# Attention phase of a transformer layer: weighed sums in one PSUM bank, output projection in its own bank

## The chip, the cores and the metric

The kernel runs on one core of one Trainium2 chip. The metric is the device time of one execution in microseconds (us). The engines are named as the profile names them: PE (TensorE matmuls; PEld its weight loads), DVE (VectorE), ACT (ScalarE), POOL (GpSimd) and SP (SyncE, which issues the DMAs).

## The reference

The input is x of shape 8 x 1024 x 512 in fp32 (8 sequences of 1024 positions). One layer is computed:

```
x = x + LN(attention(LN(x)))          # 16 heads of 32, causal softmax, scale 1/sqrt(512), then @ Wo
x = x + LN(ffn(LN(x)))                # 512 -> 2048 -> 512, with a sine term in the hidden layer
LN(y) = (y - mean(y)) / sqrt(var(y) + 1e-5)
```

The change touches only the attention: scores, softmax, the weighed sum of V, the product with Wo, its LN and the residual x.

## The kernel before

The kernel has three phases, one after the other: QKV, attention, FFN. To keep fp32 accuracy with fp16 matmuls, operands are split in a high and a low fp16 half, and a product is taken as high*high + high*low + low*high.

**Attention** loops over the 8 sequences (the index i), in each over 4 units (u; a unit is a group of 4 heads), and in each unit over 20 slots (k). A slot is one step (c, j): the scores of keys block j (128 keys) against query chunk c (256 queries) for the 4 heads. A step whose block begins in the second half of the chunk is half as wide. The order of all work is written out by slots, and each engine runs through the same slots in its own program order, tied to the others by semaphores. The stage of the first sequence (`FIRST`), the six that follow in a loop (`MIDDLE`), the last (`LAST`) and a `DRAIN` differ only in what they leave out.

In slot k:

- **PE** issues, in four parts, the scores of slot k (`scores`, L742, in two halves into one of the two buffers of `pst`; they wait until the exponentials of slot k-2 are done), the items of the shared ring, and the weighed sums (`weigh`, L761) of slot k-6 (`LAG`). In `weigh` V stands as high and low halves side by side (33 columns each, the 33rd a one for the denominator), so that a head costs two matmuls: prob_hi times 66 columns, prob_lo times 33. The two query blocks t of a chunk have a bank of `acc` each.
- The **shared ring** is the two banks of `pw`. An item (`shared`, L711) waits until the item two before it is released by DVE. Items are 38 score pieces a unit (to find the next unit's row maxima, `piece`), one transpose of the maxima at slot 17 (`max`), four transposes of the outputs (`turn`) and, before the change, the output projection of a query tile (`wo`: 12 matmuls of 512 columns).
- **ACT** does the exponentials of slot k (`exponentials`, L810), rounds those of slot k-1 to prob_hi (`high`, L817) and, two slots after a projection, scales y for its LN (`wo_norm`, L824).
- **POOL** forms prob_lo of slot k-1 (`low`, L926), then, one slot after a projection, four tiny steps of the LN (`wo_small`, L932), and three slots after it the residual (`wo_add`, L946).
- **DVE** reads the ring: a maximum for each piece (L849), two passes for a turn (L883, L885), for a projection the statistics (L891) and a copy to y (L893). It also joins the maxima of the two halves of the keys (L852), adds the two V halves of a finished query block (`sums`, L868: 264 columns to 132), and divides by the denominator (`normalise`, L874 and L876).
- **SP** stores a tile four slots after its projection and loads the x of the tile after the next.

The eight projections of a sequence begin in its last unit: `WO_AT` puts them at slots 10, 14 and 18 of unit 3 and at slots 2, 6, 10, 14 and 18 of unit 0 of the next sequence. These slots are called tile slots below. For the last sequence `WO_AT_LAST` places them closer, and some fall into the drain.

ACT may be at most four slots ahead of POOL (five buffers of prob), and every instruction waits for its turn in its own engine's order: a wait holds all that stands behind it.

Of the kernel before, what the change touches and what calls it, by code (L numbers as in the profile page):

```python
# [24 lines left out]
ALU = mybir.AluOpType  # L25
ACT = mybir.ActivationFunctionType
# [354 lines left out]
WO_AT_LAST = [10, 12, 14, 16, 19, 21, 28, 30]  # L381
WO_SMALL, WO_NORM, WO_ADD, WO_STORE = 1, 2, 3, 4
# [5 lines left out]
class Stage:  # L388
# [25 lines left out]
    def shared_work(self):  # L414

        out = []
        for u, k in self.slots:
# [9 lines left out]
            out += [(u, k, "wo", b, m) for b, m in self.tiles(u, k, 0)]  # L427
# [31 lines left out]
def attention_phase(nc, x, w_o, q_pow2, q_scale, qk_parts, v_parts, x1):  # L459
# [11 lines left out]
    with ctx:  # L471
# [25 lines left out]
        mx2 = sb("mx2", [P, HPG, QT - TPC])  # L497
        nm = sb("nm", [HPG * QT, 2, P], F16)
        osum = sb("osum", [P, TQ, HPG, VF])
# [6 lines left out]
        small = sb("small", [P, YR, 4])  # L506
        half = sb("half", [P, 1])
        eps = sb("eps", [P, 1])
        minus = sb("minus", [P, 1])
# [4 lines left out]
        acc = ps("acc", [P, TQ, CH])  # L514
# [11 lines left out]
        acc_read, rden_done, o_done, oT_hi = sem("acc_read"), sem("rden_done"), sem("o_done"), sem("oT_hi")  # L526
        stats_done, mv_done, small_done = sem("stats_done"), sem("mv_done"), sem("small_done")
        xr_loaded = [sem(f"xr_loaded{b}") for b in range(2)]
        y_norm, y_done = sem("y_norm"), sem("y_done")
# [21 lines left out]
        with nc.Block() as wblock:  # L551
# [61 lines left out]
            def _(pool):  # L613
# [6 lines left out]
                pool.memset(minus[:, :], -1.0)  # L620
# [15 lines left out]
        with nc.Block() as block:  # L636
# [59 lines left out]
            def _(pe):  # L696
# [14 lines left out]
                def shared(i, at, before, what, unit, m, stage):  # L711
# [13 lines left out]
                    elif what == "turn":  # L725
# [3 lines left out]
                    else:  # L729

                        if m % TQ == 0:

                            turn = next((n for n, it in enumerate(stage.work)
                                         if it[2:] == ("turn", UNITS * unit + UNITS - 1, m // TQ)), 0)
                            pe.wait_ge(released, before + turn + 1)
                        terms = [(g, a, w) for g in range(GROUPS) for w, a in PASSES]
                        for j, (g, a, w) in enumerate(terms):
                            last = pe.matmul(pw[:, bank, :], oT[:, a, g, m * P:(m + 1) * P], wo[:, w, g, :],
                                             start=(j == 0), stop=(j == len(terms) - 1))
                    last.then_inc(work_done, 1)  # L740
# [20 lines left out]
                def weigh(i, u, k, t):  # L761
# [10 lines left out]
                    if j == 0:  # L772
                        wait(pe, acc_read, TQ * (NC * v + c - 1) + t + 1)
                    for h in range(HPG):
                        for part, skip in ((prob_hi, 0), (prob_lo, VF)):

                            last = pe.matmul(acc[:, t, h * VH + skip:(h + 1) * VH],  # L779
                                             part[:, k % HR, h, t * P:(t + 1) * P],  # L780
                                             vt[:, b, j, h * VH:(h + 1) * VH - skip],
                                             start=(j == 0 and h == 0 and not skip),
                                             stop=(j == TQ * c + t and h == HPG - 1 and skip > 0))
# [5 lines left out]
                def run(i, stage):  # L789
                    before = work_before(i, stage)  # L790
                    for u, k in stage.slots:
# [4 lines left out]
                        for part in range(PARTS):  # L796
# [4 lines left out]
                            for at, what, unit, m in (items[part:part + 1] if part < PARTS - 1 else items[part:]):  # L801
                                shared(i, at, before, what, unit, m, stage)

# [5 lines left out]
            def _(act):  # L809
# [14 lines left out]
                def wo_norm(i, t):  # L824
                    act.wait_ge(small_done, 4 * (QT * i + t) + 4)
                    act.activation(y[:, t % YR, :], y[:, t % YR, :], ACT.Identity, bias=small[:, t % YR, 3:4],
                                   scale=small[:, t % YR, 1:2]).then_inc(y_norm, 1)

                def run(i, stage):
                    for u, k in stage.slots:  # L830
# [5 lines left out]
                        for b, t in stage.tiles(u, k, WO_NORM):  # L836
                            wo_norm(i + b, t)
# [4 lines left out]
            def _(dve):  # L842
                def maxima(i, at, before, what, unit, m, bank):
                    dve.wait_ge(work_done, before + at + 1)
                    if what == "piece":
                        qt, half_, heads, n = PIECES[m]
                        out = mx2[:, heads[0]:heads[-1] + 1, qt - TPC] if half_ else mx[:, heads[0]:heads[-1] + 1, qt]
# [15 lines left out]
                def sums(i, u, c, t):  # L863

                    dve.wait_ge(pv_done, NS * (UNITS * i + u) + STEPS.index((c, TQ * c + t)) + 1)
                    if t == 0:
                        wait(dve, o_done, NC * (UNITS * i + u) + c)
                    dve.tensor_reduce(osum[:, t], acc[:, t, 0:HPG * VH].rearrange("p (h a f) -> p h f a", a=VP, f=VF),  # L868
                                      AX_X, ALU.add).then_inc(acc_read, 1)

                def normalise(i, u, c):
                    n = NC * (UNITS * i + u) + c
                    dve.wait_ge(acc_read, TQ * (n + 1))
                    dve.reciprocal(rden[:, :, :], osum[:, :, :, HD]).then_inc(rden_done, 1)  # L874
                    dve.wait_ge(rden_done, n + 1)
                    dve.tensor_tensor(o[:, c % 2].rearrange("p t (h f) -> p t h f", f=HD), osum[:, :, :, 0:HD],  # L876
# [11 lines left out]
                def wo_stats(i, t, at, before, bank):  # L888
                    s, n = t % YR, QT * i + t
                    dve.wait_ge(work_done, before + at + 1)  # L890
                    dve.bn_stats(stats[:, s, :], pw[:, bank, :]).then_inc(stats_done, 1)  # L891
# [568 lines left out]
```

## Time and profile before

| | us |
|---|---|
| median of 3 runs | 3631.97 |
| lowest, highest run | 3630.35, 3638.47 |
| the profiled execution, its own time | 3645.58 |
| its span, first to last instruction | 3643.8 |
| attention phase in it, about | 617 to 2190 |

The profiled execution lies 13.6 us above the median and has 1.8 us outside its span. Durations below are from this one execution. The granted clock is PE's, as a share of 2.4 GHz; 0.50 is 1.2 GHz.

The views are read like this. A row of the windows has the stretch and its length, then for PE, PEld, DVE, ACT and POOL the busy us and (xinstructions), then the granted clock, the DMA share and GB/s. A row of the timeline has start, duration, engine, line, tiles, shapes, count and, in brackets, the idle time before it and what ended it; equal instructions in a row are merged. A row of the waits has who waited <- for whom, the us in total, the times and the longest. A row of the groups has line, engine, operation, out<-in, shapes and count, then busy us, mean ns of one, and the idle time before with what ended it.

### The profile page before, as it was taken

What the parts mean: (1) busy time and instruction counts of PE and PEld (TensorE: products, weight loads), DVE (VectorE), ACT (ScalarE), POOL (GpSimd) and SP (SyncE); (2) the same over time, 40 slices, a digit from 0 to 9 for tenths busy, and PEclk for the clock granted to TensorE, in tenths of its full rate; (3) what the DMA queues carried; (4) which work ended last, traced back from release to release, by engine and by line L of the source; (5) the groups of instructions that cost most, each with busy time, mean ns of one, the idle gap of its engine ahead of it and who ended that gap; (6) DMA issues with size and microseconds to landing.
All of it is one profiled execution on the core that took longest, in us unless ns stands there. A gap on an engine that the chain in (4) does not pass through costs nothing. (4 is left out here: it accounts for less than half of the span.)

```text
span 3643.8 us, 69980 instructions
## 1 busy us (share of the span) xinstructions
PE 3210.2 (88%) x25389; PEld 1800.5 (49%) x25389; DVE 2468.9 (68%) x4477; ACT 2125.5 (58%) x2708; POOL 1468.3 (40%) x1087
## 2 busy tenths in 40 slices
PE   6999996888888887888888773999999999999998
PEld 2444442655555565656555541444444444444443
DVE  5444445988878787878788846566666666666665
ACT  2222221977878797969787873445454455445544
POOL 0000001988888898989898880000000000000000
PEclk9999996988898989999999986999999999999999
DMA  3334433122221312222222213001100000000000
GB/s 128 124 120 139 133 108 95 48 60 73 60 74 44 95 49 79 65 64 67 66 66 72 67 36 124 1 24 35 36 24 24 24 24 24 24 24 24 24 24 24
DMA packets 183089, 219.95 MB, mean 60 GB/s; under 512 B 15184, under 2 KB 129936, under 8 KB 182288
## 3 DMA queue, kind: packets, MB, share of 16 engines
q1 hardware_dynamic: 182800, 215.83, 19.0%
q8 instruction: 214, 3.51, 0.4%
q14 instruction: 75, 0.61, 0.1%
HBM read 130.84 MB, written 84.41 MB: 59 GB/s over the span
## 5 line engine op out<-in xcount | busy, mean ns | idle before, releaser
L929 POOL TENSOR_TENSOR a_prob_lo<-a_prob,a_prob_hi 128x1024 f16<-128x1024 f32 (+1 forms) x640 | 1237.7, 1958 | 203.4 <-ACT a_prob_hi L821 202.5
L849 DVE TENSOR_REDUCE a_mx<-a_pw 128x1 f32<-128x512 f32 (+3 forms) x1216 | 755.2, 657 | 142.0 <-PE a_pw L707 102.1
L814 ACT ACTIVATE a_prob<-a_pst,a_lift,a_exp_scale 128x1024 f32<-128x1024 f32 (+1 forms) x640 | 717.0, 1120 | 192.3 <-PE a_pst L756 97.8
L1376 PE MATMUL f_py<-f_w,f_act 128*128 128x512 f16 x3072 | 707.2, 380 | 22.1 <-DVE f_work L1142 12.8
L1366 PE MATMUL f_ph<-f_xT,f_w 128*128 128x512 f16 x3072 | 706.0, 380 | 0.4 <-issue 0.4
L821 ACT ACTIVATE a_prob_hi<-a_prob 128x1024 f16<-128x1024 f32 (+1 forms) x640 | 622.4, 973 | 0.0
L702 PE MATMUL a_pw<-a_kp,a_qp 96*128 96x512 f16 (+3 forms) x1536 | 499.5, 362 | 138.1 <-DVE a_mx L849 101.3
L1097 POOL TENSOR_TENSOR f_ve<-f_mv,f_eps 128x4 f32<-128x4 f32 x32 | 9.0, 282 | 1384.9 <-DVE f_mv L1123 1384.9
L751 PE MATMUL a_pst<-a_qp,a_kp 98*128 98x256 f16 (+1 forms) x2560 | 497.3, 279 | 78.6 <-ACT a_prob L814 55.8
L1314 ACT ACTIVATE f_hidden_work<-f_ph,f_turn,f_fold 128x512 f32<-128x512 f32 x256 | 199.0, 777 | 597.2 <-PE f_ph L1366 596.0
L1376 PEld LDWEIGHTS f_py<-f_w,f_act 128*128 128x128 f16 x3072 | 298.6, 98 | 379.8 <-issue 21.8
L1366 PEld LDWEIGHTS f_ph<-f_xT,f_w 128*128 128x128 f16 x3072 | 300.6, 98 | 364.4 <-issue 4.2
L779 PE MATMUL a_acc<-a_vt,a_prob_hi 128*128 128x66 f16 x4608 | 394.2, 196 | 1.6 <-POOL a_prob_lo L929 1.6
L1169 DVE TENSOR_SCALAR f_hidden_work<-f_hidden_work 128x512 f32<-128x512 f32 x256 | 108.3, 423 | 407.1 <-ACT f_hidden_work L1314 405.0
L779 PE MATMUL a_acc<-a_vt,a_prob_lo 128*128 128x33 f16 x4608 | 379.1, 184 | 0.0
L779 PEld LDWEIGHTS a_acc<-a_vt,a_prob_hi 128*128 128x128 f16 x4608 | 342.5, 102 | 39.4 <-POOL a_prob_lo L929 1.7
L318 PE MATMUL q_pm<-q_xT,q_w 128*128 128x512 f16 x1536 | 340.7, 380 | 6.9 <-DVE q_xT L211 6.9
L779 PEld LDWEIGHTS a_acc<-a_vt,a_prob_lo 128*128 128x128 f16 x4608 | 312.0, 98 | 39.2 <-issue 12.8
L751 PEld LDWEIGHTS a_pst<-a_qp,a_kp 98*128 98x128 f16 x2560 | 206.3, 103 | 155.8 <-ACT a_prob L814 65.2
L702 PEld LDWEIGHTS a_pw<-a_kp,a_qp 96*128 96x128 f16 x1536 | 143.2, 104 | 251.5 <-DVE a_mx L849 161.4
L318 PEld LDWEIGHTS q_pm<-q_xT,q_w 128*128 128x128 f16 x1536 | 150.6, 98 | 182.8 <-DVE q_xT L211 7.3
L273 ACT ACTIVATE q_stage<-q_pm 128x512 f16<-128x512 f32 x128 | 76.4, 597 | 259.4 <-PE q_pm L318 259.4
(174 smaller groups left out, 3934.7 us busy)
## 6 DMA issues: line engine op xcount, KB each, us to landing
qk_parts<-q_stage SPq DMA_DIRECT2D x128, 256.0 KB, 2.1
a_qp<-qk_parts SPq DMA_DIRECT2D x192, 128.0 KB, 2.6
a_kp<-qk_parts SPq DMA_DIRECT2D x192, 128.0 KB, 2.8
v_parts<-q_vstage SPq DMA_DIRECT2D x16, 1056.0 KB, 5.1
a_vt<-v_parts SPq DMA_DIRECT2D x32, 528.0 KB, 4.1
q_x<-in_L_attn_h_dram SPq DMA_DIRECT2D x16, 1024.0 KB, 7.7
a_xr<-in_L_attn_h_dram SPq DMA_DIRECT2D x64, 256.0 KB, 3.2
x<-a_y SPq DMA_DIRECT2D x64, 256.0 KB, 2.1
```

Of the source, the lines that this page charges most:

```text
L318: last = pe.matmul(pm[:, m % BANKS, :], lhs, rhs, start=(j == 0), stop=(j == len(terms) - 1))
L702: last = pe.matmul(pw[:, bank, s * n:(s + 1) * n], qp[b][0:KQ, h, i * P:(i + 1) * P], kp[b][0:KQ, h, half_ * CH:half_ * CH + n], start=(s ...
L751: last = pe.matmul(pst[:, slot, h, off:QC], kp[b][:, h, j * P:(j + 1) * P], qp[b][:, h, c * QC + off:(c + 1) * QC], start=(h == heads[0]), ...
L779: last = pe.matmul(acc[:, t, h * VH + skip:(h + 1) * VH], part[:, k % HR, h, t * P:(t + 1) * P], vt[:, b, j, h * VH:(h + 1) * VH - skip], ...
L814: act.activation(prob[:, k % PR, :, off:QC], pst[:, k % 2, :, off:QC], ACT.Exp, scale=exp_scale[:, :], bias=lift[:, :]).then_inc(exp_done, 1)
L821: act.activation(prob_hi[:, k % HR, :, off:QC], prob[:, k % PR, :, off:QC], ACT.Copy).then_inc(hi_done, 1)
L849: dve.tensor_reduce(out, src, AX_X, ALU.max).then_inc(released, 1)
L929: pool.tensor_tensor(prob_lo[:, k % HR, :, off:QC], prob[:, k % PR, :, off:QC], prob_hi[:, k % HR, :, off:QC], ALU.subtract).then_inc(lo_d ...
L1169: dve.tensor_scalar(whole[:, s, :], arg[:, s, :], ROUND, -ROUND, ALU.add, ALU.add).then_inc(whole_done, 1)
L1314: act.activation(arg[:, s, :], ph[:, bank_of(f), :], ACT.Identity, bias=turn0[:, f:f + 1], scale=fold[:, 0:1]).then_inc(arg_done, 1)
L1366: last = pe.matmul(ph[:, bank_of(f), :], w1s[:, a, k, f * P:(f + 1) * P], xT[:, e, b, k, :], start=(j == 0), stop=(j == len(terms) - 1))
L1376: last = pe.matmul(py[:, t, :], act_r[:, f % AR, b, t * P:(t + 1) * P], w2s[:, a, f, :], start=(f == 0 and j == 0), stop=(f == NF - 1 and ...
```

## The change

Four edits, all in the attention phase.

1. `weigh` writes both V halves onto the same 33 columns: three matmuls of 33 columns a head (prob_hi with V high, prob_hi with V low, prob_lo with V high) where there were two (66 and 33). Both query blocks of a chunk fit in one bank of `acc`. `sums` and its semaphore go; `normalise` reads PSUM. The first weighed sum of a chunk waits for `o_done`, the end of `normalise` of the chunk before, where it waited for `sums` of its own query block.
2. The maxima of the second half of the queries are written side by side into `mx2` and joined by one reduction that reads one SBUF tile (L852 read two).
3. The projection leaves the shared ring and has a bank of its own, `pwo`, which the freed bank of `acc` gives. It stands at the end of its slot, after the weighed sums; it waits until the tile before is out (`y_done`).
4. The LN's end is regrouped: POOL does three tiny steps and no addition; ACT computes mean*rstd - x in place of the scaled y (`shift_x`); DVE gives the output in one pass from PSUM and that (`wo_out`, which stands first in its slot). DVE's copy from PSUM to y goes. The slots move: small 1, ACT's step 1 (before 2), output 2 (before POOL's addition at 3), store 3 (before 4). `WO_AT_LAST` is spaced by three.

The diff, cut to its core:

```
-WO_AT_LAST = [10, 12, 14, 16, 19, 21, 28, 30]
-WO_SMALL, WO_NORM, WO_ADD, WO_STORE = 1, 2, 3, 4
+WO_AT_LAST = [10, 13, 16, 19, 22, 25, 28, 31]
+WO_SMALL, WO_NORM, WO_OUT, WO_STORE = 1, 1, 2, 3
...
-        acc = ps("acc", [P, TQ, CH])
+        acc = ps("acc", [P, CH])
+        pwo = ps("pwo", [P, D])
...
+                def project(i, before, b, t, stage):
+                    n = QT * (i + b) + t
+                    wait(pe, y_done, n)
...
+                    for j, (g, a, w) in enumerate(terms):
+                        last = pe.matmul(pwo[:, :], oT[:, a, g, t * P:(t + 1) * P], wo[:, w, g, :], start=(j == 0),
+                                         stop=(j == len(terms) - 1))
+                    last.then_inc(wo_done, 1)
...
-                    if j == 0:
-                        wait(pe, acc_read, TQ * (NC * v + c - 1) + t + 1)
+                    if j == 0 and t == 0:
+                        wait(pe, o_done, NC * v + c)
                     for h in range(HPG):
-                        for part, skip in ((prob_hi, 0), (prob_lo, VF)):
...
+                        for part, low in ((prob_hi, 0), (prob_hi, VF), (prob_lo, 0)):
+                            col = h * VH + low
+                            last = pe.matmul(acc[:, (t * HPG + h) * VF:(t * HPG + h + 1) * VF],
...
-                def wo_norm(i, t):
-                    act.wait_ge(small_done, 4 * (QT * i + t) + 4)
-                    act.activation(y[:, t % YR, :], y[:, t % YR, :], ACT.Identity, bias=small[:, t % YR, 3:4],
-                                   scale=small[:, t % YR, 1:2]).then_inc(y_norm, 1)
+                def shift_x(i, t):
+                    act.wait_ge(small_done, 3 * (QT * i + t) + 3)
+                    act.wait_ge(xr_loaded[t % 2], 16 * (QT // 2 * i + t // 2 + 1))
+                    act.activation(xr[:, t % 2, :], xr[:, t % 2, :], ACT.Identity, bias=small[:, t % YR, 2:3],
+                                   scale=-1.0).then_inc(x_shifted, 1)
...
-                            dve.tensor_tensor(mx[:, :, TPC:QT], mx[:, :, TPC:QT], mx2[:, :, :], ALU.max
-                                              ).then_inc(max_ready, 1)
+                            dve.tensor_reduce(mx[:, :, TPC:QT], mx2[:, :, :, :], AX_X, ALU.max).then_inc(max_ready, 1)
...
+                def wo_out(i, t):
+                    s, n = t % YR, QT * i + t
+                    dve.wait_ge(x_shifted, n + 1)
+                    wait(dve, y_stored[s], 16 * (QT // YR * i + t // YR))
+                    dve.scalar_tensor_tensor(y[:, s, :], pwo[:, :], small[:, s, 1:2], xr[:, t % 2, :], ALU.mult,
+                                             ALU.subtract
+                                             ).then_inc(y_done, 1)
...
                 def run(i, stage):
                     before = work_before(i, stage)
                     for u, k in stage.slots:
+                        for b, t in stage.tiles(u, k, WO_OUT):
+                            wo_out(i + b, t)
                         for at, what, unit, m in stage.at(u, k):
                             shared(i, at, before, what, unit, m, stage)
...
-                def wo_add(i, t):
...
-                    pool.tensor_tensor(y[:, s, :], y[:, s, :], xr[:, t % 2, :], ALU.add).then_inc(y_done, 1)
```

## Rows read from the trace of the kernel before

**Rows 1.** The page of the profile, its first line.

```profile
span 3643.8 us, 69980 instructions
```

**Rows 2.** Windows: unit 3, then units 0, 1, 2 of the next sequence.

```profile
1728.50:1783.60 55.10, 44.82 (x515) 30.43 (x514) 42.55 (x77) 39.86 (x43) 45.40 (x32) 0.86 0.21 59
1783.60:1839.00 55.40, 47.32 (x574) 31.18 (x573) 41.54 (x88) 41.98 (x45) 46.75 (x45) 0.99 0.25 77
1839.00:1881.50 42.50, 33.76 (x495) 25.03 (x492) 34.77 (x66) 38.47 (x43) 40.83 (x25) 0.96 0.30 88
1881.50:1923.20 41.70, 34.87 (x481) 26.51 (x478) 37.15 (x65) 37.88 (x41) 39.95 (x22) 0.88 0.16 45
```

**Rows 3.** Waits, attention phase: us, times, longest.

```profile
POOL a_prob_lo L929 <- ACT a_prob_hi L821: 202.5, 143, 49.0
PEld a_pw L702 <- DVE a_mx L849: 144.1, 171, 2.6
ACT a_y L826 <- POOL a_small L943: 143.8, 62, 7.9
```

**Rows 4.** Timeline of POOL across one tile.

```profile
1803.90 3.42 POOL L929 TENSOR_TENSOR a_prob_lo<-a_prob,a_prob_hi 128x512 f16<-128x512 f32 x2
1807.28 0.19 POOL L936 TENSOR_TENSOR a_small<-a_mv,a_eps 128x1 f32<-128x1 f32 x1
...
1808.44 0.19 POOL L943 TENSOR_TENSOR a_small<-a_small,a_minus 128x1 f32<-128x1 f32 x1
1808.58 2.12 POOL L929 TENSOR_TENSOR a_prob_lo<-a_prob,a_prob_hi 128x1024 f16<-128x1024 f32 x1
1811.59 2.13 POOL L929 TENSOR_TENSOR a_prob_lo<-a_prob,a_prob_hi 128x1024 f16<-128x1024 f32 x1 [0.89 <-ACT a_prob_hi L821]
1813.68 1.28 POOL L950 TENSOR_TENSOR a_y<-a_y,a_xr 128x512 f32<-128x512 f32 x1
```

**Rows 5.** Timeline of ACT over the same stretch.

```profile
1805.18 1.04 ACT L821 ACTIVATE a_prob_hi<-a_prob 128x1024 f16<-128x1024 f32 x1
1808.66 0.81 ACT L826 ACTIVATE a_y<-a_y,a_small 128x512 f32<-128x512 f32 x1 [2.44 <-POOL a_small L943]
1809.38 1.19 ACT L814 ACTIVATE a_prob<-a_pst,a_lift,a_exp_scale 128x1024 f32<-128x1024 f32 x1
1810.47 1.04 ACT L821 ACTIVATE a_prob_hi<-a_prob 128x1024 f16<-128x1024 f32 x1
...
1820.65 0.81 ACT L826 ACTIVATE a_y<-a_y,a_small 128x512 f32<-128x512 f32 x1 [3.10 <-POOL a_small L943]
```

**Rows 6.** Timeline of PE over the same stretch.

```profile
1809.97 2.76 PE L738 MATMUL a_pw<-a_wo,a_oT 128*128 128x512 f16 x12
1812.57 0.19 PE L779 MATMUL a_acc<-a_vt,a_prob_hi 128*128 128x66 f16 x1
...
1812.63 0.19 PE L779 MATMUL a_acc<-a_vt,a_prob_hi 128*128 128x66 f16 x1
...
1812.80 0.27 PE L751 MATMUL a_pst<-a_qp,a_kp 98*128 98x128 f16 x2
```

**Rows 7.** Groups of DVE, shapes apart, whole span.

```profile
L849 DVE TENSOR_REDUCE a_mx<-a_pw 128x1 f32<-128x512 f32 x768 | 499.5, 684 | 56.1 <-PE a_pw L702 31.2 <-PE a_pw L707 20.9
...
L876 DVE TENSOR_TENSOR a_o<-a_osum,a_rden 128x256 f32<-128x256 f32 x128 | 159.8, 1248 | 4.4
...
L868 DVE TENSOR_REDUCE a_osum<-a_acc 128x132 f32<-128x264 f32 x256 | 107.3, 420 | 12.2 <-PE a_acc L779 12.1
...
L885 DVE TENSOR_TENSOR a_oT<-a_pw,a_oT 128x256 f16<-128x256 f32 x128 | 54.3, 424 | 4.4
...
L852 DVE TENSOR_TENSOR a_mx<-a_mx 128x16 f32<-128x16 f32 x32 | 40.4, 1261 | 1.1
```

**Rows 8.** Windows: an idle stretch of PE, and the next.

```profile
1842.70:1845.90 3.20, 0.00 (x0) 0.00 (x0) 0.40 (x1) 1.45 (x3) 2.58 (x6) 1.00 0.73 191
1846.50:1849.90 3.40, 3.40 (x32) 2.48 (x31) 1.89 (x3) 3.40 (x5) 2.95 (x2) 0.50 0.00 0
```

More of the change, by code:

```diff
@@ L724, in shared @@
                                             ident[:, :])
[L725 removed]
+                    else:
                         pe.wait_ge(o_done, NC * (UNITS * i + unit) + m + 1)
@@ L728, in shared @@
                             last = pe.transpose(pw[:, bank, t * P:(t + 1) * P], o[:, m % 2, t, :], ident[:, :])
[L729 to L739, printed above, removed]
-                    last.then_inc(work_done, 1)
+                    last.then_inc(work_done, 1)
+                def project(i, before, b, t, stage):
+                    n = QT * (i + b) + t
+                    wait(pe, y_done, n)
+                    if t % TQ == 0:
+                        turn = next((n for n, it in enumerate(stage.work)
+                                     if it[2:] == ("turn", UNITS * b + UNITS - 1, t // TQ)), -1)
+                        pe.wait_ge(released, before + turn + 1)
+                    terms = [(g, a, w) for g in range(GROUPS) for w, a in PASSES]
+                    for j, (g, a, w) in enumerate(terms):
+                        last = pe.matmul(pwo[:, :], oT[:, a, g, t * P:(t + 1) * P], wo[:, w, g, :], start=(j == 0),
+                                         stop=(j == len(terms) - 1))
+                    last.then_inc(wo_done, 1)
                 def scores(i, u, k, heads):
@@ L771, in weigh @@
                             pe.wait_ge(v_loaded[b], 16 * (2 * i + u // 2 + 1))
-                    if j == 0:
-                        wait(pe, acc_read, TQ * (NC * v + c - 1) + t + 1)
+                    if j == 0 and t == 0:
+                        wait(pe, o_done, NC * v + c)
                     for h in range(HPG):
-                        for part, skip in ((prob_hi, 0), (prob_lo, VF)):
[L779 to L783, printed above, removed]
+                        for part, low in ((prob_hi, 0), (prob_hi, VF), (prob_lo, 0)):
+                            col = h * VH + low
+                            last = pe.matmul(acc[:, (t * HPG + h) * VF:(t * HPG + h + 1) * VF],
+                                             part[:, k % HR, h, t * P:(t + 1) * P], vt[:, b, j, col:col + VF],
+                                             start=(j == 0 and t == 0 and h == 0 and part is prob_hi and not low),
+                                             stop=(j == TQ * c + t and part is prob_lo), skip_group_check=True)
                     if t == TQ - 1:
@@ L802, in run @@
                                 shared(i, at, before, what, unit, m, stage)
+                        for b, t in stage.tiles(u, k, 0):
+                            project(i, before, b, t, stage)
                 for at, (what, m) in enumerate(AHEAD):
@@ L901, in shared @@
                         turned(i, unit, m, at, before, bank)
-                    elif what == "wo":
-                        wo_stats(i + unit, m, at, before, bank)
                     else:
@@ L912, in run @@
                         e = stage.earlier(u, k, LAG)
-                        if e:
-                            c, j = STEPS[e[1]]
-                            if j >= TQ * c:
-                                sums(i, e[0], c, j - TQ * c)
-                            if e[1] in LAST_OF_C:
-                                normalise(i, e[0], c)
+                        if e and e[1] in LAST_OF_C:
+                            normalise(i, e[0], STEPS[e[1]][0])
+                        for b, t in stage.tiles(u, k, 0):
+                            wo_stats(i + b, t)
                 for at, (what, m) in enumerate(AHEAD):
```

51 lines of the change are left out of this document (16 added, 35 removed).

## The prediction

> **What bounds the kernel now.** The windows of the four units come first. Unit 1 and unit 2 have few or no tile slots and take 42.5 and 41.7 us for 20 slots; units 3 and 0, which hold the eight projections of a sequence, take 55.1 and 55.4 [rows 2]. The busiest engine of unit 2 is POOL, 39.95 of 41.7 us: away from the tiles POOL paces the phase, at about 2.1 us a slot, and ACT, DVE and PE have 4 to 7 us to spare. The tiles cost the rest: 194.7 us for the four units against 4 x 41.7 = 167 is 28 us, 3.5 us a tile.
>
> The waits then say where that is lost: ACT waits 143.8 us, 62 times, for the last tiny LN step of POOL; POOL waits 202.5 us for ACT's prob_hi; PE's weight loads wait 144.1 us in the shared ring for a maximum of DVE [rows 3]. The timeline shows how the first two hang together. ACT ends a prob_hi at 1806.2 and is idle 2.44 us until POOL, behind two prob_lo, has done its LN steps (1807.28 to 1808.63). Then ACT scales y (0.81), takes its next exponential at 1809.38 and the next prob_hi at 1810.47, done at 1811.51 [rows 4, 5]. Meanwhile POOL still has one prob_lo to do, 2.12 us from 1808.58, since the scaling stands two slots after the projection; it is idle for only 0.89 us [rows 4]. From one scaling to the next, four slots, it is 1820.65 - 1808.66 = 12.0 us [rows 5].
>
> **The change, part by part.**
>
> *Weighed sums.* PE gets one matmul more a head and query block, 4,608 in all. Their columns are the same (66 + 33 against 3 x 33), so by columns it is free. But a pair starts every 0.06 us (1812.57, 1812.63) [rows 6], while 99 columns at 2.4 GHz are 0.041: each of the two takes about 28 ns however narrow. I take 28 ns for the third: 4,608 x 0.028 = +129 us of PE time, 4.0 us a unit. The Trainium skill speaks against the edit in the same way ("TensorE: Matmul & The Clock Gate", Back-to-back issue gap): start-to-start of a narrow matmul doesn't fall below about 25 ns; by that figure it would be 115 us, by columns alone 0. In unit 2 PE is busy 34.9 of 41.7 us [rows 2], so the 4 us fit beside POOL there; they lie on the path only where PE does, below.
>
> *DVE.* The sums go: 107.3 us. `normalise` took 1,248 ns for 256 columns from SBUF, where the turn's subtraction, as wide but with a PSUM operand, took 424; I take 424 for it, 128 x 0.82 = -105 us. The join took 1,261 ns for 16 columns; a reduction of 32 I put at 0.15 to 0.42 us, -27 to -35 us [rows 7]. Ends: nothing saved beside the sums, or all 247 us. The Trainium skill ("GPSIMD Engine Reference", Key points) says that POOL contends with those DVE instructions that have two SBUF inputs; both slow ones have two, and after the change neither has, which is why I go by the 424. The output pass replaces the copy, each one 512-wide pass over PSUM like a maximum (684 ns) [rows 7]: 0. DVE is not the pace of a unit (37.15 of 41.7) [rows 2], but it delays PE's ring here and there, so unit 2 has 1.75 us in which POOL isn't busy. With DVE relieved I take 2.0 us a unit; 48 of 80 slots of a sequence are away from tiles, 8 x 2.4 = 19.2 units: -38 us (ends 0 and -48, which leaves POOL's own 39.95).
>
> The new wait of the first weighed sum for `normalise` of the chunk before comes once a chunk. Behind it on PE stand the rest of the slot and the next scores. DVE ends `normalise` about 0.6 us after it ended the last sum, and two halves of scores and two ring items of PE (some 1 us) lie between. I take 0; at 0.4 us each it would be 128 x 0.4 = 51 us of PE time, hidden by POOL away from the tiles.
>
> *POOL.* A tile loses the addition (1.28) and a tiny step (0.27) [rows 4]: 64 x 1.5 = -96 us of work.
>
> *The LN step one slot earlier.* Here I expect the loss. ACT's step for tile slot s now stands in slot s+1, behind prob_hi of slot s, and waits for POOL's tiny steps of the same slot, which stand behind prob_lo of slot s. POOL can't begin that one before prob_hi of slot s ends. So POOL has nothing in hand when its tiny steps are done: it stays idle while ACT shifts, does an exponential and a prob_hi. And DVE's output pass stands first in slot s+2 and waits for ACT; behind it on DVE stand all ring items of slot s+2. PE can take two more items and the first scores of slot s+3, then its ring is full. The scores of the next tile slot, its projection, and the scores after that, on which ACT's next exponential waits, come only afterwards. So nearly everything is one loop, from ACT's step to the next:
>
> - output pass 0.7 and hand-over 0.1; one maximum 0.68 and hand-over 0.1 [rows 7]: 1.6
> - PE: rest of slot s+3 and slot s+4. A full slot is 1,024 columns of scores and about as many of pieces, at 0.216 us per 512 (the 12 matmuls start over 2.60) [rows 6], 24 matmuls of 28 ns and masks, 1.65 us; nearly two of them, with DVE's pace of 0.68 a maximum: 3.3
> - projection 2.6 and the next scores with a piece between them (1,536 columns at the same rate 0.65, and 0.2 for the end of the last) [rows 6]: 3.5
> - exponential 1.09 and prob_hi 1.04 [rows 5]: 2.1
> - prob_lo 2.13 and its hand-over, three tiny steps 1.1 (four took 1.35) [rows 4]: 3.3
> - ACT's step and hand-over 0.85 [rows 5]
>
> The sum is 14.65; every other tile has a half-width exponential in it, -0.2: 14.5 us against 12.0, +2.5 a tile. Some 60 of the 64 tiles stand in full slots: +150 us. Of the drain, where one bank serialises the last tiles, I expect +3.
>
> *PE's clock.* In this loop PE works 4 x 1.65 + 2.6 and about 1 us of hand-overs, 10.2 of 14.5 us; the other 4.3 us are one idle stretch. The trace has such a stretch of 3.4 us (no matmul in 1842.70 to 1845.90, clock 1.00), and from 1846.50 to 1849.90 PE, busy throughout, was granted 0.50 [rows 8]. 3.4 us at 1.2 GHz is 1.7 us of work lost, and here it falls on the loop's PE part; 0.5 of it hides behind DVE's maxima. I take 1.2 us a tile, +72 us (ends: 0, and two such stretches a tile, 204).
>
> **Sum.** -38 + 150 + 3 + 72 = +187 us. The profiled execution has a span of 3643.8 [rows 1] and took 3645.6, so its own time becomes 3833; it lies 13.6 above the median of the runs, so I predict 3632 + 187 = 3819 us.
>
> **Rivals.**
>
> 1. *The loop at full clock.* The stretch is shorter or the clock holds: 3632 + 115 = 3747. For it: unit 0 had 0.99 with five tiles in it [rows 2].
> 2. *Only POOL is drained.* PE gets ahead in spite of DVE's wait, and the period is POOL's: four prob_lo of 2.19 with hand-over, 1.1, and 2.96 idle (from the last tiny step's end to the next prob_hi's end and its hand-over, 1808.63 to 1811.59) [rows 4]: 12.8, +0.8 a tile: 3632 + 48 - 38 = 3642. Against it: DVE's order.
> 3. *PE becomes the pace.* Its 129 us come on top wherever its order is tight: 3761.
> 4. *Faster: POOL's relief decides.* ACT waited for POOL at 62 of 64 tiles already; if the step one slot earlier takes the place of that wait without lengthening it, a tile is 1.5 us cheaper in POOL: -90 - 38, 3504 us. It decides if POOL still has a prob_lo in hand when the tiny steps end, that is if ACT is a slot further ahead than the program order lets it be. The order speaks against it; that POOL is the busiest engine, for it.
>
> **Chances.** Forecast 0.52, rival 1 0.16, rival 2 0.08, rival 3 0.06, rival 4 0.18. The measurement of this kernel can tell about 0.2% (7 us) from no change. Rival 2 lies near that bound and I split it: faster 0.18, same 0.04, slower 0.78. The range runs from 3640, which takes in rivals 1 to 3, to 3900, near which the clock's larger price leads; outside stay rival 4 and a small rest. The forecast's own range is 3740 to 3900.
>
> **What the profile after would show.** ACT's step waits 3.3 us or more for POOL at nearly every tile, and POOL's wait for prob_hi grows from 202 us by about 130. The period is 14 to 16 us; unit 0 takes 65 or more, unit 2 about 40. PE has an idle stretch near 4 us a tile and 0.50 behind it. `normalise` is near 424 ns, the third matmul starts 28 ns after the second. The forecast is wrong if the period stays near 12 us, or if POOL starts a prob_lo right behind its tiny steps.

## The result and the profile after

The changed kernel takes 3815.4 us in the median of 4 runs (3811.4 to 3826.3), the kernel before 3633.6: a ratio of 1.050, 95% interval 1.048 to 1.053. It is slower by 5.0%; the prediction was 3819 us. The page of the profiled execution:

```profile
span 3817.5 us, 78439 instructions
...
PE 3297.1 (86%) x29997; PEld 1900.7 (50%) x29997; DVE 2247.4 (59%) x4221; ACT 2123.4 (56%) x2708; POOL 1363.9 (36%) x958
```

PE has 4,608 matmuls more, DVE is 221.5 us and POOL 104.4 us less busy, and the span is 173.7 us longer than before [rows 1]. The windows of the same four units, 3, 0, 1 and 2, answer to [rows 2]:

```profile
1616.60:1676.10 59.50, 45.23 (x670) 32.38 (x668) 33.03 (x69) 40.74 (x44) 44.84 (x31) 0.87 0.21 62
1676.10:1756.80 80.70, 57.49 (x709) 38.74 (x707) 37.96 (x77) 42.51 (x45) 43.04 (x35) 0.80 0.21 60
1756.80:1797.70 40.90, 36.10 (x645) 28.53 (x646) 31.23 (x60) 37.65 (x41) 34.70 (x19) 0.93 0.21 62
1797.70:1835.00 37.30, 34.41 (x615) 27.15 (x612) 28.36 (x57) 37.30 (x41) 37.30 (x21) 0.95 0.20 56
```

Units 1 and 2 are faster than before (40.9 and 37.3 us where they were 42.5 and 41.7), the two units with tiles much slower (59.5 and 80.7 where they were 55.1 and 55.4). The clock in unit 0 fell from 0.99 to 0.80. The waits over the attention phase answer to [rows 3]:

```profile
POOL a_prob_lo L926 <- ACT a_prob_hi L820: 463.4, 210, 49.9
DVE a_y L893 <- ACT a_xr L826: 264.0, 64, 6.4
ACT a_xr L826 <- POOL a_small L937: 232.3, 64, 9.2
...
PEld a_pw L699 <- DVE a_mx L850: 191.9, 81, 5.1
```

ACT's wait for the tiny steps went from 143.8 to 232.3 us. New is DVE's, 264.0 us for ACT's `shift_x`; POOL's wait for prob_hi went from 202.5 to 463.4. Now one tile of unit 0, on four engines. ACT:

```profile
1702.75 1.04 ACT L820 ACTIVATE a_prob_hi<-a_prob 128x1024 f16<-128x1024 f32 x1
1707.16 0.72 ACT L826 ACTIVATE a_xr<-a_xr,a_small 128x512 f32<-128x512 f32 x1 [3.37 <-POOL a_small L937]
1707.79 1.19 ACT L813 ACTIVATE a_prob<-a_pst,a_lift,a_exp_scale 128x1024 f32<-128x1024 f32 x1
...
1718.97 0.78 ACT L813 ACTIVATE a_prob<-a_pst,a_lift,a_exp_scale 128x512 f32<-128x512 f32 x1 [2.15 <-PE a_pst L755]
1719.65 1.05 ACT L820 ACTIVATE a_prob_hi<-a_prob 128x1024 f16<-128x1024 f32 x1
1723.98 0.72 ACT L826 ACTIVATE a_xr<-a_xr,a_small 128x512 f32<-128x512 f32 x1 [3.28 <-POOL a_small L937]
```

POOL over the same stretch:

```profile
1703.87 2.13 POOL L926 TENSOR_TENSOR a_prob_lo<-a_prob,a_prob_hi 128x1024 f16<-128x1024 f32 x1 [3.16 <-ACT a_prob_hi L820]
1705.95 0.19 POOL L933 TENSOR_TENSOR a_small<-a_mv,a_eps 128x1 f32<-128x1 f32 x1
...
1706.85 0.19 POOL L937 TENSOR_TENSOR a_small<-a_mv,a_small 128x1 f32<-128x1 f32 x1
1710.00 2.13 POOL L926 TENSOR_TENSOR a_prob_lo<-a_prob,a_prob_hi 128x1024 f16<-128x1024 f32 x1 [2.96 <-ACT a_prob_hi L820]
```

DVE:

```profile
1708.01 0.75 DVE L893 SCALAR_TENSOR_TENSOR a_y<-a_pwo,a_small,a_xr 128x512 f32<-128x512 f32 x1 [3.41 <-ACT a_xr L826]
1708.68 1.28 DVE L850 TENSOR_REDUCE a_mx<-a_pw 128x1 f32<-128x512 f32 x2
```

And PE:

```profile
1705.28 0.38 PE L750 MATMUL a_pst<-a_qp,a_kp 98*128 98x256 f16 x2
1709.42 0.61 PE L699 MATMUL a_pw<-a_kp,a_qp 96*128 96x256 f16 x2 [3.76 <-DVE a_mx L850]
...
1715.51 2.75 PE L737 MATMUL a_pwo<-a_wo,a_oT 128*128 128x512 f16 x12
1718.10 0.28 PE L750 MATMUL a_pst<-a_qp,a_kp 98*128 98x128 f16 x2
```

Read them as one chain. ACT ends a prob_hi at 1703.79; POOL does its prob_lo (2.13) and the three tiny steps until 1707.04; ACT, idle for 3.37 us, does its step until 1707.88. Only then DVE, idle 3.41 us, gives the output and reads a maximum; only then PE, idle 3.76 us, gets on, at 1709.42. POOL meanwhile is idle 2.96 us: it has no prob_lo in hand, where it had one in [rows 4]. PE reaches the next projection at 1715.51, the scores behind it release the exponential at 1718.97, and so to the next step of ACT at 1723.98: 16.8 us, where [rows 5] has 12.0. The windows of this stretch, with PE's clock:

```profile
1705.70:1709.40 3.70, 0.00 (x0) 0.00 (x0) 1.39 (x3) 2.24 (x3) 1.19 (x4) 0.84 0.00 0
1709.40:1712.80 3.40, 3.38 (x38) 2.67 (x39) 2.63 (x4) 2.62 (x3) 2.13 (x1) 0.50 0.50 156
1712.80:1716.20 3.40, 3.40 (x39) 2.25 (x38) 2.23 (x5) 1.58 (x3) 2.12 (x1) 0.67 0.01 3
```

PE, idle through the first, works through the second at 0.50 (1.2 GHz) and part of the third.

The smaller prices, from the groups by shape, from the join's line (minimum, median, maximum) and from PE's timeline:

```profile
L869 DVE TENSOR_TENSOR a_o<-a_acc,a_rden 128x256 f32<-128x256 f32 x128 | 54.3, 424 | 4.4
...
L893 DVE SCALAR_TENSOR_TENSOR a_y<-a_pwo,a_small,a_xr 128x512 f32<-128x512 f32 x64 | 48.0, 750 | 264.0 <-ACT a_xr L826 264.0
```

```profile
L853 DVE TENSOR_REDUCE a_mx<-a_mx x32: 185/186/188, 622.3 to 2260.7; 128x16 f32<-128x32 f32 x32
```

```profile
1719.12 0.18 PE L777 MATMUL a_acc<-a_vt,a_prob_lo 128*128 128x33 f16 x1
1719.15 0.20 PE L777 MATMUL a_acc<-a_vt,a_prob_hi 128*128 128x33 f16 x2
1719.20 0.18 PE L777 MATMUL a_acc<-a_vt,a_prob_lo 128*128 128x33 f16 x1
```

`normalise` takes 424 ns (1,248 in [rows 7]), the join 186 ns (1,261). From the prob_lo matmul of one head to that of the next, three matmuls on, it is 0.08 us (1719.12 to 1719.20), where two took 0.06 [rows 6].

### The profile page after: what moved, and what is told of

It is laid out like the page before. It is cut to its first block and busy times, and to the rows that moved or that the text cites. A ratio compares the mean times of both kernels' runs of the same rounds, so it can differ in the third digit from the quotient of the medians.

```text
span 3817.5 us, 78439 instructions
## 1 busy us (share of the span) xinstructions
PE 3297.1 (86%) x29997; PEld 1900.7 (50%) x29997; DVE 2247.4 (59%) x4221; ACT 2123.4 (56%) x2708; POOL 1363.9 (36%) x958
## 5 line engine op out<-in xcount | busy, mean ns | idle before, releaser
L926 POOL TENSOR_TENSOR a_prob_lo<-a_prob,a_prob_hi 128x1024 f16<-128x1024 f32 (+1 forms) x640 | 1221.5, 1948 | 464.1 <-ACT a_prob_hi L820 463.4
L813 ACT ACTIVATE a_prob<-a_pst,a_lift,a_exp_scale 128x1024 f32<-128x1024 f32 (+1 forms) x640 | 745.6, 1165 | 281.9 <-PE a_pst L755 151.4
L1362 PE MATMUL f_py<-f_w,f_act 128*128 128x512 f16 x3072 | 707.2, 380 | 21.0 <-DVE f_work L1128 12.8
L820 ACT ACTIVATE a_prob_hi<-a_prob 128x1024 f16<-128x1024 f32 (+1 forms) x640 | 650.2, 1016 | 0.0
L777 PEld LDWEIGHTS a_acc<-a_vt,a_prob_hi 128*128 128x128 f16 x9216 | 443.0, 99 | 110.6 <-DVE a_o L869 33.1
L777 PE MATMUL a_acc<-a_vt,a_prob_hi 128*128 128x33 f16 x9216 | 469.0, 181 | 20.2 <-DVE a_o L869 20.2
L777 PE MATMUL a_acc<-a_vt,a_prob_lo 128*128 128x33 f16 x4608 | 439.5, 179 | 0.0
L777 PEld LDWEIGHTS a_acc<-a_vt,a_prob_lo 128*128 128x128 f16 x4608 | 371.2, 97 | 0.0
L737 PE MATMUL a_pwo<-a_wo,a_oT 128*128 128x512 f16 x768 | 206.2, 425 | 27.0 <-DVE a_y L893 22.6
```

The costliest lines, as they stand in the source:

```text
L737: last = pe.matmul(pwo[:, :], oT[:, a, g, t * P:(t + 1) * P], wo[:, w, g, :], start=(j == 0), stop=(j == len(terms) - 1))
L777: last = pe.matmul(acc[:, (t * HPG + h) * VF:(t * HPG + h + 1) * VF], part[:, k % HR, h, t * P:(t + 1) * P], vt[:, b, j, col:col + VF], st ...
L813: act.activation(prob[:, k % PR, :, off:QC], pst[:, k % 2, :, off:QC], ACT.Exp, scale=exp_scale[:, :], bias=lift[:, :]).then_inc(exp_done, 1)
L820: act.activation(prob_hi[:, k % HR, :, off:QC], prob[:, k % PR, :, off:QC], ACT.Copy).then_inc(hi_done, 1)
L926: pool.tensor_tensor(prob_lo[:, k % HR, :, off:QC], prob[:, k % PR, :, off:QC], prob_hi[:, k % HR, :, off:QC], ALU.subtract).then_inc(lo_d ...
L1362: last = pe.matmul(py[:, t, :], act_r[:, f % AR, b, t * P:(t + 1) * P], w2s[:, a, f, :], start=(f == 0 and j == 0), stop=(f == NF - 1 and ...
```

## The experiments

All times are medians; ratios, with their 95% intervals, are to the kernel before, which ran between the other kernels. It was measured anew beside each group of runs and had 3633.6, 3629.6, 3628.0 and 3622.6 us, so differences in us between kernels of different groups are uncertain by some us. "Period" is the mean interval between two steps of ACT, over the seven intervals of each of the first seven sequences, read off the timeline: 11.85 us before, 15.9 after.

### The step of ACT one slot later

```
-WO_SMALL, WO_NORM, WO_OUT, WO_STORE = 1, 1, 2, 3
+WO_SMALL, WO_NORM, WO_OUT, WO_STORE = 1, 2, 3, 4
```

> The changed kernel with ACT's step one slot later (slot 2 after the projection, as before the change), the output pass in slot 3 and the store in slot 4; everything else stays. Theory (ACT's step in slot 1 drains POOL and closes the loop over DVE, PE and the projection): the period from one ACT step to the next falls from 16.0 to 10.8 to 11.5 us, since POOL now has a prob_lo in hand while ACT works, and the time to 3460 to 3530 us, below the kernel before. Rival (the 4,608 extra matmuls make PE the pace around the tiles): the period stays above 14 us and the time above 3700. Rival (the wait for normalise, or the projection's single bank, is what costs): the same, above 3700.

Measured: 3737.1 us (1.028, 1.024 to 1.032), period 14.7. The theory missed: 78 us come back, not some 320, since I had let DVE's wait out of this expectation. The numbers are those that both rivals name, a period above 14 and a time above 3700. That it is nonetheless not the extra matmuls or the single bank comes out only below, where both are kept and the time falls under that of the kernel before. From the waits:

```profile
DVE a_y L893 <- ACT a_xr L826: 163.3, 62, 5.7
...
ACT a_xr L826 <- POOL a_small L937: 104.5, 59, 8.4
```

ACT waits 104.5 us, less than before the change, but DVE still 163.3, since its pass stands first in the slot right after ACT's step.

### The output pass at the end of its slot

```
-                        for b, t in stage.tiles(u, k, WO_OUT):
-                            wo_out(i + b, t)
                         for at, what, unit, m in stage.at(u, k):
                             shared(i, at, before, what, unit, m, stage)
...
                         for b, t in stage.tiles(u, k, 0):
                             wo_stats(i + b, t)
+                        for b, t in stage.tiles(u, k, WO_OUT):
+                            wo_out(i + b, t)
```

> The changed kernel with DVE's output pass at the end of its slot instead of first in it; ACT's step stays in slot 1. It tells how much of the loss comes through DVE and the ring. Theory: with the ring items ahead of the wait, PE keeps its lead and only POOL is drained, a period of 12.8 to 13.6 us where it is 16.0, and 3600 to 3650 us. Rival (draining POOL alone makes the loss, DVE's place doesn't matter): the period stays near 16 and the time within 15 us of 3815.

Measured: 3725.5 us (1.025, 1.021 to 1.029), period 14.4, outside both ranges. DVE's place is worth 90 us, so the rival falls; but what is left costs far more than the 3600 to 3650 us that I put on it. The waits:

```profile
ACT a_xr L826 <- POOL a_small L937: 230.7, 64, 8.4
DVE a_y L893 <- ACT a_xr L826: 162.8, 59, 5.7
```

ACT's stays at 230.7 us. DVE's is still 162.8, so this run does not show POOL's drain alone.

### Useless matmuls in PE's idle stretch, first try

```
+                            if part == 0 and stage.this and list(stage.tiles(u, k, 3)):
+                                for _ in range(16):
+                                    pe.matmul(pst[:, k % 2, 2:4, :].rearrange("p h n -> p (h n)"), wo[:, 0, 0, 0:P],
+                                              wo[:, 0, 1, :], start=True, stop=True)
```

> The changed kernel with 16 useless matmuls of 512 columns on PE in the third slot after each projection, after the first half of the scores and ahead of the ring item at which PE otherwise stands idle for 3.7 to 5 us; they write into the half of the score buffer that the next scores overwrite, so nothing waits for them and the results are the same. They are to keep PE busy through the idle stretch (16 x 0.216 = 3.5 us at full clock). Theory (1.2 us a tile, ends 0 and 3.4, are lost because PE comes out of the stretch at 0.50): the clock stays at 1.00 around the tiles, the period falls from 16.0 to about 14.6 and the time by 70 to 90 us, to about 3735. Rival (the clock's fall costs nothing, since the loop's other engines set the period): no change, 3815. Rival (the filler itself delays PE): slower than 3815.

Measured: 3811.5 us (1.049, 1.044 to 1.053), period 15.3. Taken alone this speaks for the rival. The single periods say why it doesn't: most fell to between 13.7 and 15.3, the third rose from 16.7 in the mean to 20.6, in some sequences to 21 and over. Slot 0 has three pieces, so behind the third and the last tile PE's ring is full within slot 0, a slot earlier, and the filler of slot 1 comes after the stretch as pure delay. The test was not clean; it is repeated below.

### The kernel before with ACT's step one slot earlier

```
-WO_SMALL, WO_NORM, WO_ADD, WO_STORE = 1, 2, 3, 4
+WO_SMALL, WO_NORM, WO_ADD, WO_STORE = 1, 1, 3, 4
```

> The kernel before with one number changed: ACT's scaling of y in slot 1 after the projection instead of slot 2. POOL's addition and the store stay where they are; DVE waits for nothing new. It tells what draining POOL costs by itself. Theory: POOL is idle for about 2.9 us behind its tiny steps instead of 0.9 and still has the addition, so the period goes from 12.0 to 14.3 us and the time to 3730 to 3780. Rival (ACT waits for POOL at 62 of 64 tiles anyway, so the earlier slot only takes the place of that wait): within 15 us of 3634.

Measured: 3800.8 us (1.045, 1.041 to 1.049), period 14.7. One number in the kernel before costs 171 us, nearly the net loss of the change, with the old projection, the old sums and no new wait of DVE. The theory holds, the size was 20 us beyond its range. It is not all that the tiles cost in the changed kernel: there the period is 15.9, and the time won elsewhere hides a part (below). ACT's wait:

```profile
ACT a_y L826 <- POOL a_small L943: 249.2, 64, 7.3
```

### Both moves together

```
-WO_SMALL, WO_NORM, WO_OUT, WO_STORE = 1, 1, 2, 3
+WO_SMALL, WO_NORM, WO_OUT, WO_STORE = 1, 2, 3, 4
...
                         if e and e[1] in LAST_OF_C:
                             normalise(i, e[0], STEPS[e[1]][0])
+                        for b, t in stage.tiles(u, k, WO_OUT):
+                            wo_out(i + b, t)
                         for b, t in stage.tiles(u, k, 0):
                             wo_stats(i + b, t)
```

> Both moves of the first two runs together: ACT's step in slot 2, the output pass in slot 3 behind the ring items and normalise of its slot (ahead of the statistics of a next tile). Each alone left a period of 14.4 to 14.7 us. Theory (two waits in series make the loop, POOL's for ACT and DVE's for ACT, and each alone still holds PE back): without both the period is 11 to 12.3 us and the time 3490 to 3560, below the kernel before. Rival (what is left is PE's own: the extra matmuls and the projection at the end of its slot, before which DVE has no place): the period stays above 13.5 us and the time above 3650.

Measured: 3545.5 us (0.978, 0.972 to 0.983), period 11.2. The moves alone gave 78 and 90 us, together 270. That is what two waits in series predict, each of which alone still takes PE's lead. The 4,608 extra matmuls and the projection's bank are unchanged here, so they were not what held the first run above 3700. The waits:

```profile
ACT a_xr L826 <- POOL a_small L937: 106.0, 59, 8.4
...
DVE a_y L893 <- ACT a_xr L826: 57.6, 52, 5.8
```

### POOL's tiny steps ahead of prob_lo

```
+                        for b, t in stage.tiles(u, k, WO_SMALL):
+                            wo_small(i + b, t)
                         if e:
                             low(i, *e)
-                        for b, t in stage.tiles(u, k, WO_SMALL):
-                            wo_small(i + b, t)
```

> The changed kernel with two statements of POOL exchanged: the three tiny steps of a tile stand ahead of the prob_lo of their slot instead of behind it. ACT's step stays in slot 1, DVE's pass first in slot 2. Theory (it is the prob_lo of 2.13 us and the three steps between prob_hi and ACT's step that drain POOL and hold DVE): ACT then finds the steps done, waits under 0.5 us, POOL has its prob_lo to do meanwhile, and DVE is held at most until prob_hi is done: a period of 11 to 12.5 us and 3490 to 3570 us. Rival (POOL's place of the steps doesn't matter, since ACT's step as such stands behind prob_hi and DVE behind it): above 3700.

Measured: 3579.0 us (0.986, 0.981 to 0.992), period 11.9. Two exchanged statements on POOL are worth 236 us, with ACT's step still in slot 1 and DVE's pass still first in slot 2. So not the slot number as such but the prob_lo and the three steps between ACT's prob_hi and its step make the loop. The time is 9 us above the range. The waits, 264.0 and 232.3 us in the changed kernel:

```profile
DVE a_y L893 <- ACT a_xr L826: 70.7, 47, 4.5
...
ACT a_xr L826 <- POOL a_small L937: 47.8, 19, 9.2
```

### The filler again, where the stretch is

```
+                            if part == 0 and stage.this and [t for _, t in stage.tiles(u, k, 3) if t not in (2, 7)]:
```

> The filler again, 16 useless matmuls of 512 columns, but not for the third and the last tile of a sequence, where PE's idle stretch lies a slot earlier and the filler came behind it (a period of 21 us there, against 17). In the other periods the first filler gave 14.3 where it had been 15.4 and 16.8. Theory (the half clock costs about 1.2 us a tile where PE is on the loop): 111.6 us for the seven periods of a sequence become about 103.5, and the time 3750 to 3770. Rival (the clock costs nothing, the first filler's result of 4 us is all): 3800 to 3815.

Measured: 3748.7 us (1.033, 1.027 to 1.039), period 14.6: 66.8 us less than the changed kernel and 1 us below the theory's range. PE at the same tile as above:

```profile
1660.86 3.62 PE L801 MATMUL a_pst<-a_wo 128*128 128x512 f16 x16
1664.79 0.39 PE L699 MATMUL a_pw<-a_kp,a_qp 96*128 96x256 f16 x2 [0.32 <-DVE a_mx L855]
...
1668.93 2.75 PE L737 MATMUL a_pwo<-a_wo,a_oT 128*128 128x512 f16 x12
```

and the windows there, and over the attention phase:

```profile
1661.00:1664.70 3.70, 3.47 (x17) 1.37 (x14) 1.31 (x3) 2.17 (x3) 1.26 (x4) 1.00 0.00 0
1664.70:1668.10 3.40, 3.22 (x47) 2.53 (x47) 3.36 (x8) 2.80 (x4) 2.45 (x2) 1.00 0.47 154
```

```profile
617.00:2293.00 1676.00, 1453.06 (x21656) 1022.92 (x21656) 1013.32 (x2046) 1259.81 (x1344) 1277.92 (x832) 0.96 0.20 60
```

PE gets on 0.32 us after the filler, at 1.00, and reaches the projection 4.14 us later (1664.79 to 1668.93); without the filler it took 6.09. The other terms of the loop are the same. Over the phase the clock is 0.96, and for the changed kernel:

```profile
617.00:2364.00 1747.00, 1377.20 (x20955) 1004.10 (x20954) 1025.46 (x2049) 1262.98 (x1344) 1278.56 (x832) 0.87 0.20 57
```

### The kernel before with one bank for the weighed sums

The first edit alone (three matmuls a head, no `sums`, `normalise` from PSUM and the wait for it).

```
-                    if j == 0:
-                        wait(pe, acc_read, TQ * (NC * v + c - 1) + t + 1)
+                    if j == 0 and t == 0:
+                        wait(pe, o_done, NC * v + c)
...
-                        for part, skip in ((prob_hi, 0), (prob_lo, VF)):
+                        for part, low in ((prob_hi, 0), (prob_hi, VF), (prob_lo, 0)):
```

> The kernel before with the first edit alone: three matmuls of 33 columns a head into one bank, no sums, normalise from PSUM, the wait for normalise of the chunk before. The projection, the LN steps and the join of the maxima are those of before. Theory (the extra matmuls hide, DVE's relief takes PE's waits away outside the tiles): units without tiles go from about 42 to 38 to 40 us, the period stays near 12, and the time is 3550 to 3600. Rival (129 us of matmuls and the wait for normalise lie on the path): 3680 to 3760.

Measured: 3619.7 us (0.997, 0.994 to 1.000), period 11.7. Neither: the 4,608 matmuls and the wait are hidden, but unit 2 still takes 41.1 to 41.9 us. Its slots run at ACT's 2.04 us, and then one interval of 5.7 us follows at the join of the maxima. Its line, with who waited for it:

```profile
L850 DVE TENSOR_TENSOR a_mx<-a_mx x32: 175/3580/5935, 619.6 to 2084.6; 128x16 f32<-128x16 f32 x32
...
  PE a_pw L723: 100.9, 30
```

The join reads two SBUF tiles. Before, it took 0.67 to 2.11 us in 30 of 32 cases, 40.4 us in all; here 16 of the 32 take 5.0 to 5.9 us and the others 0.2 to 2.1 (the median of 3.58 lies between the two groups), 98.8 us in all. DVE and POOL at one of the long ones:

```profile
1853.12 5.12 DVE L850 TENSOR_TENSOR a_mx<-a_mx 128x16 f32<-128x16 f32 x1
```

```profile
1849.82 8.38 POOL L916 TENSOR_TENSOR a_prob_lo<-a_prob,a_prob_hi 128x1024 f16<-128x1024 f32 x4
```

The join ends at 1858.24, some 0.03 us after the last of these four prob_lo; it had begun during the second. In 30 of the 32 joins before and in 29 here the end follows the end of a prob_lo in this way, by 0.03 to 0.04 us. Before, it was always that of the one under way when the join began; in the 16 long ones it was only that of the third that the join ran into. So it is POOL that holds the join. That POOL now works on without a pause is the likely reason that two ends are passed over, but no run shows it by itself.

### The join alone, and with the first edit

```
-                            dve.tensor_tensor(mx[:, :, TPC:QT], mx[:, :, TPC:QT], mx2[:, :, :], ALU.max
-                                              ).then_inc(max_ready, 1)
+                            dve.tensor_reduce(mx[:, :, TPC:QT], mx2[:, :, :, :], AX_X, ALU.max).then_inc(max_ready, 1)
```

In the kernel before:

> The kernel before with the second edit alone, the join as one reduction. Theory (there the join takes 1.26 us in the mean and only now and then ends a wait that matters): 10 to 35 us less, 3595 to 3620. Rival (POOL paces the units there and the join is hidden): within 8 us of 3629.

Measured: 3596.1 us (0.992, 0.989 to 0.994), as the theory has it.

In the one-bank kernel:

> The first two edits without the move of the projection and of the LN steps: the one-bank kernel of the last call with the join of the maxima as one reduction. In the one-bank kernel the join, which reads two SBUF tiles while POOL works without a gap, took 3.6 us in the median and up to 5.9, and PE waited for it 100.9 us. Theory (the two edits need each other: the first takes away the pauses of POOL in which the join ran, the second takes the join out of POOL's way): units without tiles go from 41.8 to 37.3 us, the time to 3510 to 3550. Rival (the join was only the last of several waits): 3590 to 3620.

Measured: 3553.0 us (0.981, 0.978 to 0.984); unit 2 takes 37.3 us, as expected, and the time is 3 us above the range. By the ratios the first edit alone gives 0.3%, the second 0.8%, both 1.9%: they need each other, as the theory has it. The period stays at 11.7: what they give lies away from the tiles.

### The repairs on top of each other

Tiny steps first and the output pass behind the ring items, ACT's step in slot 1:

> The changed kernel with the tiny steps of POOL ahead of prob_lo, and the output pass behind the ring items of its slot; ACT's step stays in slot 1. With the output pass first it was 3579. Theory (what DVE still waits for ACT, 70.7 us, is the difference to the kernel with both moves): a period near 11.3, 3535 to 3555. Rival (ACT's step in slot 1 still stands before exponentials that POOL needs): 3565 to 3580.

Measured: 3512.4 us (0.969, 0.966 to 0.972), period 10.8. Better than the theory's range by 23 us. With ACT's step in slot 2 and the pass in slot 3 as well:

> All three repairs: tiny steps ahead of prob_lo, ACT's step in slot 2, output pass in slot 3 behind the ring items. With ACT's step in slot 2 and the pass behind the items it was 3546, with 106 us of ACT's waits for the tiny steps. Theory (those waits shorten the period by up to 1 us): 3500 to 3540, the fastest of all. Rival (PE's projection sets the period by now): 3540 to 3550.

Measured: 3496.2 us (0.965, 0.962 to 0.968), period 10.5, the fastest of all, 4 us below the theory's range and 126 us below the kernel before as measured beside it. Its waits and its attention phase:

```profile
POOL a_prob_lo L926 <- ACT a_prob_hi L820: 121.9, 105, 50.0
...
ACT a_xr L826 <- POOL a_small L937: 33.8, 6, 8.4
...
DVE a_y L893 <- ACT a_xr L826: 16.0, 8, 4.4
```

```profile
617.00:2040.00 1423.00, 1269.81 (x20955) 943.17 (x20954) 1013.18 (x2049) 1250.35 (x1345) 1276.62 (x834) 0.98 0.24 71
```

ACT's and DVE's waits are all but gone, POOL's is down from 463 to 122 us, and the clock is 0.98 over the phase.

## Why the prediction was right, point by point

**ACT's step one slot earlier, the loop** was the step that decided, and the runs show it from both sides: put into the kernel before it costs about 170 us, and without its two consequences the changed kernel gains 270. How the rest of what the tiles cost is shared between DVE's new wait and the other edits no single run tells: in the kernel before with this one number the slots at the tiles took 163 us more, in the changed kernel 259 (reckoned below). POOL's idle time behind the tiny steps is 2.96 us, as worked out. Term by term, at the tile shown (+2.5 us a tile and a period of 14.5 at full clock were predicted): output pass, maximum and hand-overs 1.5 us against 1.6; projection and scores until the exponential 3.5 against 3.5; exponential (here half wide) and prob_hi 1.7 against 2.1; prob_lo and steps 3.3 against 3.3. Mis-sized is PE's part between: 4.1 us at full clock in the filled kernel, predicted 3.3. I had counted two slots' matmuls and too little of the pace that the ring's items set; here slot s+3 has three pieces and a turn. POOL's wait for prob_hi grew by 261 us, twice the 130 forecast: it is idle not only behind its tiny steps (2.96) but also before the prob_lo ahead of them (3.16), while ACT waits for PE.

**PE's clock.** Predicted 1.2 us a tile, +72 us. The clean filler gave back 66.8 us and stands at 44 of the 64 tiles (704 matmuls in its trace): 1.5 us each, and nearly 2 at the tile shown. For the other 20 no run measures it; by the same 1.5 the whole would be some 97 us, an estimate.

**Away from the tiles.** Predicted -38 us, at most -48, because POOL's own work of 39.95 us was taken for the floor of a unit. From slot 4 of unit 1 to slot 10 of unit 3, the timeline has 775.9 us over the eight sequences before and 692.1 after: -84. This is the term that failed. Unit 2 takes 37.3 us with ACT and POOL both busy throughout. POOL in the changed kernel, over unit 2 and one prob_lo more:

```profile
1796.85 40.05 POOL L926 TENSOR_TENSOR a_prob_lo<-a_prob,a_prob_hi 128x1024 f16<-128x1024 f32 x21
```

Full ones start 2.09 us apart and half ones take 1.11, so the 20 of a unit are 37.9 us of work, not 39.95. The busy time in [rows 2] was more than the unit's own: in that window POOL worked off some 1.5 us that it had left over from unit 1 (its prob_lo ended 4.2 us behind ACT's prob_hi at slot 0 of unit 2 and 2.7 at slot 0 of unit 3), and some prob_lo took up to 2.32 us. In the changed kernel that distance grows by 0.4 us over unit 2 (3.2 to 3.6), which lets the unit be shorter than 37.9. With 37.9 as the floor the term would have been 19.2 x 3.8 = -73. The bound of -48 didn't follow from unit 2 either: 41.7 less 39.95 leaves 1.75 us, 34 in all. I had also priced the join at its mean of 1.26 us, while with the sums gone and the join left as it was half of them took 5 us and more.

**Where the tiles cost more.** The 49 periods of the first seven sequences sum to 580.6 us before and 780.1 after, +199.5. The last sequence, with its tiles three slots apart, has 67.7 us from the first to the last step where it had 41.8: +25.9 us, for which I had 3 for the drain and the price of its four tiles in full slots, some 15. PE waits there 22.6 us, six times, for the output pass of the tile before, the price of the single bank, and nowhere else. The phase grew by 175.1 from the first exponential to the last step of ACT, which leaves 33.5 for the slots at the edges of the tile regions. So the tiles took +259 where 225 was predicted, and the rest gave 84 where 38 was: two misses of 34 and 46 us of opposite sign. The nearness of 3819 to 3815 owes something to that.

**The extra matmuls, `normalise`, the wait for it.** 28 ns a matmul and 424 ns are as predicted; the first edit alone, with all three, is no slower than before, neither in its time nor in its period. A head's three matmuls in 0.08 us are 27 ns each. The Trainium skill's floor of about 25 ns ("TensorE: Matmul & The Clock Gate", Back-to-back issue gap) agrees with that. That PE is not the pace kept it from costing time.

**The rivals.** Rival 3 falls with the one-bank kernel and with the repaired ones, which keep the extra matmuls. Rival 1 falls with the filler. Rival 2's price was wrong. The kernel before with ACT's step earlier is its case, without a new wait of DVE (but with POOL's addition): the period is 14.7 there and not 12.8. ACT loses the time: it waits 105 us more than before for the tiny steps and 53 us more for scores of PE, 158 in all, where the phase from the first exponential to ACT's last step is 160 us longer. Rival 4 turned out the other way round: POOL's relief is worth what it promised only where ACT's step isn't held by the prob_lo of its own slot, 3496 to 3546 us.

## What to carry to other kernels

Before a step is moved one slot earlier in a hand-written order, follow the whole circle through every queue: what stands ahead of it on its releaser, and what stands behind each new wait. Here one slot on ACT, harmless by its duration of 0.7 us, emptied POOL, stopped DVE and with it PE's ring, and a repair of one of two waits in series brought back a third or less of what both did. Look first at the order of small and large work on the releasing engine: three steps of 1.1 us in all, put ahead of one of 2.1, were worth 236 us. And the busy time of an engine in a window is not the work of that stretch: it can hold a backlog from before. Count the instructions, and take their distance where the engine runs unbroken.

## What the runs showed of the hardware

- Reading two SBUF tiles on DVE while POOL works can be far dearer than its mean suggests: the join of 16 columns took 0.18 us at the least, ended nearly always with one of POOL's prob_lo (2.13 us), and in half of the cases of the one-bank kernel only with the third (5.0 to 5.9 us); the same work with one SBUF operand took 0.19 every time. With DVE relieved elsewhere this one became slower.
- PE's half clock after an idle stretch can be measured and avoided: 3.6 us of useless matmuls in a stretch of 3.8 kept it at 1.00 and gave back 66.8 us; put one slot too late at two tiles in eight, they took nearly all of that back.
